# Two-layer block on one core: closing tiles without state sums, rearranged start and end, and the top-k passes spread later

## The diff under test

- In the closing tile of each sequence (7 and 15) TensorE leaves out the matmuls that feed `s_qk` and `s_v`, and VectorE the additions; their semaphores are counted on in their place. The loop over tiles is cut so that tile 7 is written out too. The semaphore `p_ok` goes away; its waits are on `p_su`.
- `TOP_OF`: groups 2, 3, 0, 1 take 5, 8, 9, 3 passes instead of 7, 8, 8, 2.
- In the last half-steps the product with the values goes ahead of the down projection and of the transposes of the group before; ScalarE squares the last group at once; VectorE scales and splits the gated output in place of GpSimd.
- In the start the splits of the weights into high and low parts, a power on GpSimd and the first selection passes stand in another order, and one table step of TensorE moves behind the sum of squares.

```diff
@@ -57,7 +57,7 @@
 F_PARTS = ((P, 0, 0, 3 * P, 0), (P, 1, 0, 2 * P, 3), (LAST, 1, 2 * P, P, KI - 1))
 V_F = 2 * len(F_PARTS)
 
-TOP_OF = {2: (0, 7), 3: (7, 15), 0: (15, 23), 1: (23, N_TOP - 1)}
+TOP_OF = {2: (0, 5), 3: (5, 13), 0: (13, 22), 1: (22, N_TOP - 1)}
 TOP_FIRST = 8
 TOP0_AT = 27
 Z_BANKS = (4, 7)
...
@@ -395,18 +395,31 @@
             for first in range(0, TILES, SEQ_TILES):
                 for g in range(GROUPS):
                     step(first, g)
-                with eng.Fori(first + 1, min(first + SEQ_TILES, TILES - 2)) as i:
+                last = min(first + SEQ_TILES - 1, TILES - 2)
+                with eng.Fori(first + 1, last) as i:
                     for g in range(GROUPS):
                         step(i, g)
-            for i in (TILES - 2, TILES - 1):
-                for g in range(GROUPS):
-                    step(i, g)
+                for i in range(last, first + SEQ_TILES):
+                    for g in range(GROUPS):
+                        step(i, g)
             step(TILES, 0)
             step(TILES, 1)
 
         def opens(i):
 
             return isinstance(i, int) and i < TILES and i % SEQ_TILES == 0
+
+        def closes(i):
+
+            return isinstance(i, int) and i % SEQ_TILES == SEQ_TILES - 1
+
+        def closed(i, g):
+
+            return closes(i) and g > 0 or isinstance(i, int) and g == 0 and i > 0 and closes(i - 1)
+
+        def after(i):
+
+            return isinstance(i, int) and i == TILES
 
         def has_before(i):
             return not isinstance(i, int) or i > 0
...
@@ -631,12 +644,13 @@
             y_back(4, 5, 6, 7)
             pe.wait_ge(v_deff, 1)
             pe.wait_ge(z_c, 2)
-            table(*range(LUT, 2 * LUT + 3))
+            table(*range(LUT, 2 * LUT + 2))
 
             pe.wait_ge(v_xy, 8)
             pe.wait_ge(c_sq, BLOCKS)
             pe.wait_ge(c_wosq, 4)
             mm(bank[:, 6, 0:32], ones_m, w_sq, True, True).then_inc(t_sq, 1)
+            table(2 * LUT + 2)
             pe.wait_ge(c_lut, 6)
             pe.wait_ge(v_lutlow, 6)
             l0_xnT(1)
...
@@ -697,12 +711,15 @@
                     for h in range(2):
                         ins = pe.transpose(bank[:, 5, (2 + h) * P:(3 + h) * P], es[:, g % 2, h * P:(h + 1) * P], ident[:])
                     ins.then_inc(p_esT, 1)
-                if g == 0 and has_before(i):
+                def down():
 
                     reached(pe, v_f, i, V_F, 0)
                     for c in range(KI):
                         ins = mm(bank[:, 2, 0:D], f_th[:, c, :], w_down[:, c, :], False, False)
                     ins.then_inc(p_down, 1)
+
+                if g == 0 and has_before(i) and not after(i):
+                    down()
                 if now:
                     unit(pe, c_qkT, i, g, 2, 2)
                 if now:
...
@@ -749,9 +766,8 @@
                         ins = mm(bank[:, 4, h * M:(h + 1) * M], am[:, h * P:(h + 1) * P], es[:, g % 2, h * M:(h + 1) * M], True, opens(i))
                         if not opens(i):
                             ins = mm(bank[:, 4, h * M:(h + 1) * M], qkT[:, h * P:(h + 1) * P], s_qk[:, s:s + M], False, True)
-                    ins.then_inc(p_ok, 1)
-
-                    for h in range(GH):
+
+                    for h in range(0 if closes(i) else GH):
                         ins = mm(bank[:, 4, 256 + h * M:256 + (h + 1) * M], qk[:, 512 + h * P:512 + (h + 1) * P], es[:, g % 2, h * M:(h + 1) * M], True, True)
                     ins.then_inc(p_su, 1)
 
...
@@ -774,6 +790,15 @@
                     project(bank[:, 1, :], 1, n1).then_inc(p_qk, 1)
                 if now and g in (1, 2):
                     scores()
+                if prv and after(i):
+
+                    unit(pe, v_w2, i, g - 1)
+                    for h in range(GH):
+                        q, w = h // 2, slot(h) * P
+                        ins = mm(bank[:, 6 + h % 2, 256 + q * P:256 + (q + 1) * P], wm[:, w:w + P], v_sb[:, p1 % 2, h * P:(h + 1) * P], not state and q == 0, q == 1)
+                    ins.then_inc(p_o, 1)
+                if g == 0 and after(i):
+                    down()
                 if prv2:
 
                     if isinstance(i, int) and i == 0 and g == 2:
...
@@ -788,14 +813,14 @@
                             ins = pe.transpose(bank[:, 3, :].bitcast(F16)[:, (GH * s + h) * P:(GH * s + h + 1) * P],
                                                og_part[:, s, o_slot(h) * P:(o_slot(h) + 1) * P], ident_b[:])
                     ins.then_inc(p_ogT, 1)
-                if prv:
+                if prv and not after(i):
 
                     unit(pe, v_w2, i, g - 1)
                     for h in range(GH):
                         q, w = h // 2, slot(h) * P
                         ins = mm(bank[:, 6 + h % 2, 256 + q * P:256 + (q + 1) * P], wm[:, w:w + P], v_sb[:, p1 % 2, h * P:(h + 1) * P], not state and q == 0, q == 1)
                     ins.then_inc(p_o, 1)
-                if prv:
+                if prv and not closed(i, g):
 
                     for h in range(GH):
                         lo, q = (h % 2) * M, h // 2
...
@@ -810,6 +835,8 @@
                         for h in range(GH):
                             ins = mm(bank[:, 2, 0:D], ogT[:, os, h * P:(h + 1) * P], wo_f16[:, GH * p2 + h, ws, :],
                                      p2 == 0 and h == 0 and os == ws, p2 == GROUPS - 1 and h == GH - 1 and ws == 1)
+                            if prv and closed(i, g) and h == os == ws == 0:
+                                ins.then_inc(p_s2, 1)
                     ins.then_inc(p_wo, 1)
                 if nxt:
 
...
@@ -1006,7 +1033,7 @@
                 act.wait_ge(c_scaled, n + 1)
                 if n > 0:
                     act.wait_ge(g_lo, n)
-                copy(w_f16[:, 4 + (b + 1) % 4, 0, :], w_raw[b]).then_inc(c_hi, 1)
+                copy(w_f16[:, 4 + (b + 1) % 4, 0, :], w_raw[b]).then_inc(c_apart, 1)
 
             act.wait_ge(v_scale, 8)
             w_high(0)
...
@@ -1019,8 +1046,9 @@
             w_scaled(2)
             w_scaled(3)
             l0_hT(0)
+            w_high_apart(2)
             w_high(2)
-            w_high_apart(2)
+            w_high_apart(3)
 
             def wo_high(*steps):
 
...
@@ -1042,7 +1070,6 @@
             wo_high(0, 1, 2)
             table(2)
             l0_xT(0)
-            w_high_apart(3)
 
             def step(i, g):
                 now, nxt, prv, prv2, tile1, tile2 = parts(i, g)
...
@@ -1065,15 +1092,18 @@
                     copy(esT[:, g % 2, :], bank[:, 5, 256:512]).then_inc(c_esT, 1)
                     unit(act, p_cs, i, g)
                     copy(csum[:, g * 256:(g + 1) * 256], bank[:, 3, 0:256]).then_inc(c_cs, 1)
-                if prv2:
-
-                    if now:
-                        unit(act, g_rope, i, g, 2, 2)
-                    unit(act, c_o, i, g - 2, 1, 5)
-                    unit(act, g_r, i, g - 3, 1, 2)
+                def squares(n):
+
+                    unit(act, c_o, i, n, 1, 5)
+                    unit(act, g_r, i, n - 1, 1, 2)
                     for w in range(GH):
                         act.activation(t1[:, w * P:(w + 1) * P], o_sb[:, w * P:(w + 1) * P], ACT.Square,
                                        accum_out=small[:, 4, w:w + 1]).then_inc(c_o, 1)
+
+                if prv2 and not (after(i) and g == 1):
+                    if now:
+                        unit(act, g_rope, i, g, 2, 2)
+                    squares(g - 2)
                 if g == 0 and now:
 
                     if isinstance(i, int) and i == 0:
...
@@ -1091,6 +1121,12 @@
                     act.activation(s_f16[0:S_ROWS, :], bank[0:S_ROWS, 3, 0:P], ACT.Identity, bias=s_bias[0:S_ROWS, :], scale=s_scale[0:S_ROWS, :]).then_inc(c_s1, 1)
                 if g == -1:
                     wo_high(3, 4)
+                if prv and after(i):
+                    unit(act, p_o, i, g - 1)
+                    unit(act, g_osg, i, g - 2)
+                    unit(act, c_o, i, g - 2, 5, 5)
+                    copy(o_sb, bank[:, 6:8, 256:512]).then_inc(c_o, 1)
+                    squares(g - 1)
                 if prv2:
                     unit(act, p_ogT, i, g - 2)
                     unit(act, p_wo, i, g - 3)
...
@@ -1415,11 +1451,13 @@
             for part in range(3):
                 one_hot(LUT + TOP0_AT + 2 + part)
                 l0_norm(0, part)
-                if part == 0:
-                    w_low(2)
-                l0_top(1, range(2 * part, 2 * part + 2))
+                if part != 1:
+                    w_low(2 + part // 2)
+                if part != 2:
+                    l0_top(1, range(2 * part, 2 * part + 2))
+            l0_top(1, [4])
             l0_norm(0, 3)
-            w_low(3)
+            l0_top(1, [5])
             x_low(0)
             l0_top(1, range(6, TOP_FIRST))
 
...
@@ -1486,6 +1524,17 @@
                     unit(dve, p_o, i, g - 2)
```

(38 more changed lines are left out.)

## The computation

```python
z = x_flat @ ternary_quant(W_syn).T + b_syn
k = max(1, int(N * (1.0 - TARGET_SPARSITY)))        # 102 of 1024
topv, _ = jax.lax.top_k(z, k)
thresh = topv[:, -1:]
hidden = jnp.where(z >= thresh, jax.nn.relu(z), 0.0)
out = hidden @ ternary_quant(W_out).T + b_out
...
A = jnp.einsum('bhtd,bhjd->bhtj', q, k) * scale
A = jnp.where(mask, A, 0.0)
ok = enz * jnp.einsum('bhtj,bhjm->bhtm', A, es)
qv = jax.nn.softmax(ok, axis=-1)
W2 = jnp.einsum('bhtm,bhjm->bhtj', qv * enz, es)
W2 = jnp.where(mask, W2, 0.0)
o = jnp.einsum('bhtj,bhjd->bhtd', W2, v)
o_n = o * jax.lax.rsqrt(jnp.mean(o * o, axis=-1, keepdims=True) + EPS) * g_norm_weight
o_g = o_n * (g * jax.nn.sigmoid(g))
return o_g.reshape(B, T, H * DV) @ Wo.T
...
h = jax.nn.silu(gate) * up
return _ghost_linear(h, down_idx, lut)
```

## Where the time went without the edit

| | before |
|---|---|
| median of 3 runs | 1407.51 us (1407.41 to 1407.88) |
| the profiled execution's own time | 1407.44 us |
| span in the profile | 1405.7 us |
| TensorE (PE) busy | 1312.7 us, 93% |
| VectorE (DVE) busy | 1224.5 us, 87% |
| GpSimd (POOL) busy | 793.5 us, 56% |
| ScalarE (ACT) busy | 653.1 us, 46% |
| 300 to 1300 us: PE, DVE busy | 989.65, 919.87 us of 1000 |
| chain of waits: PE, DVE, issue, POOL | 69%, 15%, 8%, 5% |
| mean granted TensorE clock | 0.984 of full |

### One profiled run, no edit

How to read it: one execution, slowest core, us unless ns; L and a number is a source line. 1 busy time by engine, 2 the same in 40 slices (tenths; PEclk the granted TensorE clock), 3 DMA queues, 4 the chain that set the end, 5 groups by cost and what they waited for, 6 DMA issues and landing times.

```text
span 1405.7 us, 29969 instructions
## 1 busy us (share of the span) xinstructions
PE 1312.7 (93%) x10252; PEld 970.2 (69%) x10252; DVE 1224.5 (87%) x1836; ACT 653.1 (46%) x1916; POOL 793.5 (56%) x904
## 2 busy tenths in 40 slices
PE   5776579999999999999999999999999999999996
PEld 3332256777777777777777767777777777777775
DVE  7898898989898999999898999899999989896542
ACT  4356634444444444444444444444444444444452
POOL 3003656565656657565656565665756565656564
PEclk9899899999999999999999999999999999999998
DMA  9260000000000000000000000000000000000000
GB/s 313 86 213 1 8 1 9 1 13 0 7 4 4 7 4 7 4 7 0 11 0 11 1 13 1 6 8 4 7 4 7 0 11 0 7 1 5 2 5 5
DMA packets 20933, 28.09 MB, mean 20 GB/s; under 512 B 2854, under 2 KB 18906, under 8 KB 19852
## 3 DMA queue, kind: packets, MB, share of 16 engines
q1 hardware_dynamic: 20876, 27.36, 5.9%
HBM read 23.16 MB, written 4.19 MB: 19 GB/s over the span
## 4 chain that ended last, share of the span: by engine, by line
PE 69%; DVE 15%; issue 8%; POOL 5%; ACT 1%; DMA 0%; POOLq 0%; DVEq 0%; SPq 0%; ACTq 0%
PE bank L519 61%; PE bank L674 3%; DVE zbuf L1162 3%; DVE top L1165 2%; DVE arena L1434 2%; PE bank L788 1%; PE bank L693 1%; DVE arena L1280 1%; PE bank L542 1%; POOL arena L1717 1%; DVE norm L1194 1%; PE bank L698 1%; POOL norm L1608 1%; POOL norm L1610 1%; POOL arena L1720 1%
## 5 line engine op out<-in xcount | busy, mean ns | idle before, releaser
L874 ACT ACTIVATE arena<-bank 128x512 f32<-128x512 f32 (+3 forms) x400 | 230.4, 610 | 420.4 <-PE bank L788 319.0
L519 PE MATMUL bank<-arena 128*128 128x128 f32 (+3 forms) x3072 | 386.1, 284 | 2.4 <-DVE arena L1468 1.7
L519 PE MATMUL bank<-w_f,x_f 128*128 128x512 f16 x1536 | 357.7, 383 | 5.5 <-POOL w_f L1639 2.3
L519 PEld LDWEIGHTS bank<-arena 128*128 128x128 f32 (+2 forms) x3072 | 327.2, 182 | 32.2 <-issue 3.9
L519 PEld LDWEIGHTS bank<-w_f,x_f 128*128 128x128 f16 x1536 | 147.4, 99 | 167.8 <-ACT arena L874 6.9
L1165 DVE MAX8 top<-zbuf 128x8 f32<-128x1024 f32 x208 | 254.0, 1221 | 9.8 <-DVE zbuf L1162 0.7
L1162 DVE MATCH_REPLACE8 zbuf<-top,zbuf 128x1024 f32<-128x1024 f32 x192 | 232.1, 1209 | 0.2
L1702 POOL TENSOR_TENSOR arena<-arena 128x512 f32<-128x512 f32 x64 | 81.5, 1274 | 240.7 <-DVE arena L1434 239.2
L1473 DVE RECIPROCAL arena<-csum 128x256 f32<-128x256 f32 x64 | 111.3, 1739 | 0.0
L1103 ACT ACTIVATE arena<-arena,small 128x64 f32<-128x64 f32 x256 | 85.5, 336 | 41.9 <-DVE small L1525 41.9
L1710 POOL TENSOR_SCALAR arena<-arena 128x256 f32<-128x256 f32 x64 | 75.3, 1176 | 39.1 <-ACT arena L1115 36.5
(11 more groups left out here) (241 smaller groups left out, 2381.9 us busy)
## 6 DMA issues: line engine op xcount, KB each, us to landing
wo<-in_u SPq DMA_DIRECT2D x4, 512.0 KB, 5.4
x_in<-in_u SPq DMA_DIRECT2D x16, 128.0 KB, 2.0
w_f<-in_wqT SPq DMA_DIRECT2D x2, 1024.0 KB, 5.9
w_f<-in_wvT SPq DMA_DIRECT2D x2, 1024.0 KB, 9.9
arena<-in_wkT SPq DMA_DIRECT2D x2, 1024.0 KB, 4.8
xy_scratch<-wo SPq DMA_DIRECT2D x4, 512.0 KB, 10.4
wo<-in_woT SPq DMA_DIRECT2D x1, 2048.0 KB, 8.3
xy_in<-xy_scratch SPq DMA_DIRECT2D x16, 128.0 KB, 2.0
```

The source lines that it names most:

```text
L519: return pe.matmul(o, lhsT, rhs, start=start, stop=stop)
L874: return act.activation(o, i_, ACT.Copy, scale=scale)
```

## Expected

The prediction took TensorE, nearly never idle mid-run, as the bound, with VectorE close behind. Gains of 19.5 us and an added stall of 24 us gave 1407.5 - 19.5 + 24 = 1412 us, range 1386 to 1418.

## Timing with the edit

Change in run time: +1.5%.

The changed kernel took 1428.16 us (median of 4 runs, 1425.98 to 1430.46) against 1407.46 us before: 1.5% slower, ratio 1.015 with a 95% interval of 1.0134 to 1.0166. The profiled execution took 1425.98 us with a span of 1424.2 us, 18.5 us above the span before. The direction was forecast, at a chance of 0.50 against 0.42 for faster, and the size was not: 1412 us was said, with 1418 us as the upper bound.

The account below looks back on a forecast made before the run.

Parts of the forecast that it names:

- the gains: Closing tiles, start and tail together: work or waits removed, 19 to 20 us less, entered in the sum as 19.5 us.
- The stall per tile: End of each tile: selected row about 2.1 us later, TensorE stalls about 1.9 us in 12 or 13 tiles, 24 us.
- 0.24 us of slack: Between the selection's hidden row ending (1049.04) and TensorE's transpose (1049.28): 0.24 us to spare, alike in every tile looked at.
- Closing tiles without state sums: Tiles 7 and 15: 1.7 us of matmuls per group removed; about 6 us gained in tile 15, 4 around tile 7.
- Start: Start of the run: VectorE's 2.96 us wait for GpSimd's power, now earlier, with earlier low parts; about 4.5 us gained.
- Order of the end: Tail: down projection (2.76 us) no longer ahead of last group's products, squares and scaling not queued together; about 5 us gained.

## Afterwards

### Why the prediction had the direction and missed the size

The main cause of the slower run is the new spread of the top-k passes (each tile is worked on in four groups, and groups 2, 3, 0, 1 take 5, 8, 9, 3 passes in place of 7, 8, 8, 2). Put alone on the old kernel, it took the time from 1407.56 to 1440.91 us, 33.4 us more. All the rest of the change without it took 1393.0 us, 14.6 us less. Both together took 1428.16 us, so that on top of the rest the spread costs 35.2 us. The path was forecast as it is in the main: two passes leave group 2, where VectorE has to wait anyway, and come back in groups 0 and 1, where it is full, so that the selected row is late and TensorE, which was nearly never idle, stalls in each tile. Two sizes in the sum failed, both the same way: the loss was put at 24 us and came to 33 to 35, the gains were put at 19.5 us and came to 14.6.

**The stall per tile: forecast 1.9 us in 12 or 13 tiles, 24 us; measured 2.5 us in 11 of 14 steps from tile to tile and 1.7 to 2.2 us in the other three, 32.8 us (between the kernels with the old and the new spread and the same rest).** The prediction took it that the two passes would make the row 2.1 us late, since part of the pass removed behind a normalisation in group 2, which VectorE can't start before GpSimd has made its scale, comes back; and it took off 0.24 us of slack.
- None of it came back. That pass made VectorE 1.14 us early in group 3, but the rotation of the next projection waits for TensorE: it began 9.12 us behind the start of the held normalisation before, and 9.04 us behind it after. The other removed pass only made VectorE's wait for GpSimd longer, from 0.61 to 2.04 us. Both added passes then cost their full time: the row ended 53.74 us behind the start of the normalisation and not 51.18, 2.56 us more.
- The slack was 0.09 us. Where TensorE really waited for the row, 0.15 us passed between the end of the row and the transpose. A gap of 0.24 us between an end and a start holds that hand-over too.
- A second path without slack was missed. VectorE's maximum for the softmax of group 1 is late by the same pass, ScalarE's exponentials wait for it, the copy of the attention output stands behind them, and TensorE's gate projection needs that copy. With one pass alone moved from group 2 to group 0, TensorE waited 0.94 us there and not at all for the row, and the tile took 77.43 us against 76.1. In the changed kernel TensorE waits 0.89 us there and 1.01 us for the row. A third pass in group 1 is only the smaller part: with 5, 9, 9, 2 passes, where TensorE never waits for the row, the tile still took 78.15 us.

**The gains: forecast 19.5 us, measured 14.6 us.**
- *Closing tiles without state sums*: forecast about 10 us (1.7 us of matmuls in each group: 6 us in tile 15 and 4 us around tile 7, the last tiles of the two sequences). With the sums put back the kernel took 1394.17 us against 1393.0 us; this and the two ratios to the kernel before give 1 to 4 us, not clear of noise. It is the largest error among the gains. In the traces 1.2 us came around tile 7. In tile 15 the groups got shorter by 0.7 us and not 1.7 (0.9 us in the first), since the squares on ScalarE, the scaling and splitting on GpSimd and the transposes behind them became the longest path, with TensorE waiting up to 0.75 us for it. The 1.7 us were also a little high: of the pair of matmul groups that takes 1.63 us, 1.11 us are left and not half (an estimate, as matmul ends are modelled). What was left, 3.2 us by the last group, was lost in the tail of the profiled execution, where TensorE's granted clock was 0.66 for 9.9 us without the sums (0.50, the lower level, from 1376 to 1380 us) and 1.00 with them; the down projection took 4.03 us and not 2.76. What made the clock fall was not tried, and one execution of each kernel was traced; TensorE had waited more just before (3.0 of 4.7 us busy ahead of the tail, against 2.8 of 4.0 us with the sums). The Trainium skill, "TensorE: Matmul & The Clock Gate", Part 1, says that "the default state is throttled, and activity releases the throttle". The fall in the tail agrees with it, but the last 9.6 us of the same execution had a granted clock of 1.00 with TensorE busy for only 3.6 us of them, so little work in a stretch did not by itself mean the lower level.
- *Start*: forecast 4.5 us, measured 4.7 us to the first transposed row in the changed kernel, 5.1 us in the run without the new spread. The wait of 2.96 us for the power on GpSimd is gone. The parts of the new start were not tried one by one.
- *Order of the end*: forecast about 5 us. The part from group 3 of tile 15 to the end was 37.5 us before and 32.3 us in the changed kernel. With the new order and the sums put back, it was 30.4 us, 7.1 us less than before. Some of that is the clock: it was 0.70 in the last 16.8 us before, and 1.00 throughout with the new order and the sums. How much is order and how much clock stays open.

The rival reading of the profile, that VectorE's wait for GpSimd (26.3 us in all, its longest after the change) is where the time goes, is wrong. With GpSimd's part made 1.2 us earlier the wait fell to 10.4 us, VectorE waited for TensorE instead, and the kernel took 1425.8 us with the same 78.6 us a tile. The Trainium skill, "Perfetto Trace Analysis", Optimization Strategies, advises, when the matmul engine waits for others, to work on "those engines that are blocking the critical path"; here the trace named GpSimd as what ended VectorE's longest wait, and the run showed that GpSimd was not on that path.

### What to carry to other kernels

Where two engines are both nearly full, treat background work as a schedule with fixed marks: find the waits of the engine that does the background work (here VectorE's for GpSimd's scale and for the projection in the next group), and count the work between the last such mark and the deadline. Here work removed ahead of a mark returned nothing, and work added behind it cost nearly all of itself (1.3 us a tile for one pass, 2.0 to 2.6 us for two). Check every consumer behind the mark, not only the obvious one. And a duration taken off a full engine is worth only the slack of the next chain (here 0.7 of 1.7 us), so list that chain's length before counting the whole duration as gain.

### What the runs showed of the hardware

- A hand-over from VectorE to TensorE took about 0.15 us from the recorded end of one to the start of the other (1067.81 to 1067.96), even when TensorE was waiting; it was 0.15 or 0.16 us in each of the 15 tiles of the changed kernel.
- Two kernels with the same matmuls in one stretch of the tail had granted clocks of 0.66 (over 9.9 us) and 1.00 (over 6.6 us) there, in one traced execution each, and the one that was 3.2 us ahead lost its lead. An earlier start of a tail is no gain by itself when TensorE then runs at the lower of its two levels, 1.2 GHz and not 2.4, for part of it.
